# Two-step graph block with attention: the flip and the weight product of the second step moved to other slots and banks

### What does this kernel compute?

```python
# block 0, on h = relu(layernorm(x))
for n in range(2):
    q = Xa @ W1.T @ W2.T ; k = Xa @ W3.T
    probs = softmax(q @ k.T)
    A = probs * (in the smallest set of largest entries that reaches 0.9) ; A = A / A.sum(-1)
    Xf = R @ Xf                      # R = row-normalised (adj + eye)
    Xa = A @ Xa
    Z = Z + Xf @ U1[n].T + Xa @ U2[n].T
x = x + layernorm(h + Z) * ln_g + ln_b
# block 1, on h = relu(layernorm(x))
Wh = h @ W
e = leaky_relu(Wh @ a_src + (Wh @ a_dst).T, 0.2)
out = x + softmax(where(adj > 0 or eye, e, -9e15)) @ Wh
```

### Which lines change?

`flip` moves from slot 8 to slot 6 and is copied to the first half of `xn`, not to `xn_t`. `wh` moves from slot 11 to slot 8 and from the ring of `ps_tp` to the fourth bank of `ps_lg`, so its semaphores are those of the side banks. The first logits of a pair go from slot 9 to slot 10 in the second step. In both steps the sums of the second tile are scaled at slot 3 in place of slot 4. What overwrites `xn` waits for `wh`, or at the end for `dst`.

```diff
+        flip_t = xn[:, 0:2, :].rearrange("p k d -> p (k d)")
...
-        SIDE = {"norm": ps_lg[:, 0, 0:512], "out": ps_lg[:, 0, 512:CH], "flip": ps_lg[:, 1, 0:512]}
+        SIDE = {"norm": ps_lg[:, 0, 0:512], "out": ps_lg[:, 0, 512:CH], "flip": ps_lg[:, 1, 0:512],
+                "wh": ps_lg[:, 1, 512:CH]}
...
+            if g >= 3 and n == 1 and s == 6:
+                yield ("flip", G - 3, 0)
             if 2 <= g < NP + 2 and s == 7:
                 yield ("out", G - 2, 0)
...
             if g >= 3 and n == 1 and s == 8:
-                yield ("flip", G - 3, 0)
-            if g >= 3 and n == 1 and s == 11:
                 yield ("wh", G - 3, 0)
...
             def store_wh(f):
-                sp.wait_ge(tp_out, ring["wh", NP + f, 0] + 1)
+                sp.wait_ge(side_out, side["wh", NP + f, 0] + 1)
...
-            sp.wait_ge(side_full, side["norm", 2 * NP - 1, 0] + 1)
+            sp.wait_ge(tp_full, ring["dst", 2 * NP - 1, 0] + 1)
...
                 if G and j == 0:
                     act.wait_ge(side_full, side["norm", G - 1, 0] + 1)
+                    if G - 2 >= NP:
+                        act.wait_ge(side_full, side["wh", G - 2, 0] + 1)
...
-                sc.copy(xn_t[:, 0:256], SIDE["flip"][:, 0:256]).then_inc(side_out, 1)
+                sc.copy(flip_t, SIDE["flip"][:, 0:256]).then_inc(side_out, 1)
...
             def wh_out(G):
-                use, f = ring["wh", G, 0], G % NP
-                bank = ps_tp[:, use % 2, 0:2 * D + 4].rearrange("p (j c) -> p j c", j=2)
-                act.wait_ge(tp_full, use + 1)
+                f = G % NP
+                bank = SIDE["wh"][:, 0:2 * D + 4].rearrange("p (j c) -> p j c", j=2)
+                act.wait_ge(side_full, side["wh", G, 0] + 1)
                 sc.copy(h2_new if f < NP - 1 else xa_nat[:, 2 * f:2 * f + 2, 0:D], bank[:, :, 0:D])
-                sc.copy(ends[:, 2 * f:2 * f + 2, :], bank[:, :, D:D + 2]).then_inc(tp_out, 1)
+                sc.copy(ends[:, 2 * f:2 * f + 2, :], bank[:, :, D:D + 2]).then_inc(side_out, 1)
...
-                        if s == 4 and 2 <= g < NP + 2:
+                        if s == 3 and 2 <= g < NP + 2:
                             sums_out(2 * (G - 2) + 1)
...
             def wh(G):
-                bank = free_bank(ring["wh", G, 0])
+                bank = side_bank("wh", G, 1, G % NP + 3)
                 pe.wait_ge(side_out, side["flip", G, 0] + 1)
                 for j in range(2):
-                    mm = t_.matmul(bank[:, (D + 2) * j:(D + 2) * j + D + 2], xn_t[:, P * j:P * j + P], gw_sb[:],
+                    mm = t_.matmul(bank[:, (D + 2) * j:(D + 2) * j + D + 2], flip_t[:, P * j:P * j + P], gw_sb[:],
                                    start=True, stop=True)
-                mm.then_inc(tp_full, 1)
+                mm.then_inc(side_full, 1)
...
-                        if g + 2 < NP and s == 9:
+                        if g + 2 < NP and s == 9 + n:
                             logits(n, g + 2, 0, 0)
```

More of the change, by code:

```diff
@@ L1655, in dst @@
                 pe.wait_ge(wa_wide_ready, 1)
-                t_.matmul(bank[:, 0:256], wa_wide, xn_t[:, 0:256], start=True, stop=True).then_inc(tp_full, 1)
+                t_.matmul(bank[:, 0:256], wa_wide, flip_t, start=True, stop=True).then_inc(tp_full, 1)
             def q_rows(G):
```

### What did one profiled run look like?

How to read it: one execution, slowest core, us unless ns; L and a number is a source line. 1 busy time by engine, 2 the same in 40 slices (tenths; PEclk the granted TensorE clock), 3 DMA queues, 4 the chain that set the end, 5 groups by cost and what they waited for, 6 DMA issues and landing times.

```text
span 2509.8 us, 44091 instructions
## 1 busy us (share of the span) xinstructions
PE 2014.0 (80%) x15407; PEld 1759.6 (70%) x15407; DVE 2078.4 (83%) x4074; ACT 1777.8 (71%) x2595; POOL 824.6 (33%) x1545
## 2 busy tenths in 40 slices
PE   6389999999999993588877786866588872999998
PEld 3168888888888981377766575755477872988888
DVE  5799999999889804988799888888988835999996
ACT  3867887788778527899877787877489522666665
POOL 3144344434434202546433352522354301111110
PEclk9589999999999996799988898988799885999999
DMA  3012222222222340022332333323133346544551
GB/s 96 4 54 92 97 95 93 93 97 95 93 92 93 99 145 4 22 75 89 79 77 46 73 79 79 79 60 78 40 80 92 77 92 208 196 180 179 190 195 53
DMA packets 77102, 235.87 MB, mean 94 GB/s; under 512 B 11424, under 2 KB 56352, under 8 KB 56352
## 3 DMA queue, kind: packets, MB, share of 16 engines
q1 hardware_dynamic: 76080, 232.50, 31.2%
q10 hardware_dynamic: 752, 0.16, 0.0%
HBM read 220.30 MB, written 12.34 MB: 93 GB/s over the span
## 4 chain that ended last, share of the span: by engine, by line
PE 30%; DVE 27%; ACT 14%; issue 12%; DVEq 9%; DMA 3%; ACTq 3%; POOLq 1%; SPq 0%; POOL 0%
PE ps_lg L1528 5%; PE ps_r L1588 4%; DVEq L1438 4%; PE ps_r L1603 4%; PE ps_tp L1578 4%; DVE cand L1182 4%; PE ps_a L1603 4%; DVE e_ring L1083 4%; DVE e_ring L1428 4%; PE ps_a L1588 3%; DVE w_buf L1175 3%; ACT unread L781 3%; ACT at_ring L853 2%; ACT e_ring L751 2%; DVEq L1244 2%
## 5 line engine op out<-in xcount | busy, mean ns | idle before, releaser
L853 ACT COPY at_ring<-ps_tp 128x512 f32<-128x512 f32 x512 | 290.7, 580 | 318.5 <-PE ps_tp L1578 314.3
L1528 PE MATMUL ps_lg<-k_t,q_cur 64*128 64x512 f32 x1024 | 298.4, 707 | 256.6 <-DVE e_ring L1083 216.0
L781 ACT ACTIVATE unread<-e_ring,minus,rate 128x4096 uint8<-128x4096 f32 x108 | 410.6, 3802 | 4.6
L1528 PEld LDWEIGHTS ps_lg<-k_t,q_cur 64*128 64x128 f32 x1024 | 101.4, 210 | 360.9 <-DVE e_ring L1083 224.2
L580 POOL TENSOR_SCALAR tgt<-zrow 128x1 f32<-128x1 f32 x64 | 162.9, 2545 | 554.0 <-ACT e_ring L751 435.4
L1182 DVE MAX8 cand<-w_buf 128x8 f32<-128x256 f32 x1024 | 339.9, 409 | 0.1
L1578 PE MATMUL ps_tp<-ident,e_ring 128*128 128x128 f32 x1728 | 273.9, 283 | 63.7 <-ACT at_ring L853 63.7
L1083 DVE TENSOR_SCALAR_CACHE_REDUCE e_ring<-ps_lg 128x2048 f32<-128x2048 f32 x108 | 247.5, 2291 | 82.5 <-PE ps_lg L1528 79.5
L1578 PEld LDWEIGHTS ps_tp<-ident,e_ring 128*128 128x128 f32 x1728 | 204.1, 145 | 133.2 <-ACT at_ring L853 76.4
L1175 DVE SCALAR_TENSOR_TENSOR w_buf<-e_ring,hi 128x4096 f32<-128x4096 f32 x54 | 242.1, 4482 | 37.4 <-ACT hi L844 30.3
L1301 DVE SCALAR_TENSOR_TENSOR e_ring<-e_ring,vst 128x4096 f32<-128x4096 f32 x43 | 191.3, 4482 | 20.8 <-issue 20.8
(11 more groups left out here) (361 smaller groups left out, 4843.4 us busy)
## 6 DMA issues: line engine op xcount, KB each, us to landing
adj_ring<-in_adjt SPq DMA_DIRECT2D x128, 1024.0 KB, 5.3
e_ring<-in_adj SPq DMA_DIRECT2D x16, 2048.0 KB, 8.4
adj_ring<-in_adj SPq DMA_DIRECT2D x16, 2048.0 KB, 8.2
q_cur<-q_scratch SPq DMA_DIRECT2D x64, 64.0 KB, 2.5
e_ring<-in_x SPq DMA_DIRECT2D x4, 512.0 KB, 6.7
z_scratch<-z_out SPq DMA_DIRECT2D x16, 128.0 KB, 2.0
k_t<-z_scratch SPq DMA_DIRECT2D x16, 128.0 KB, 2.1
k_t<-in_x SPq DMA_DIRECT2D x16, 128.0 KB, 2.2
```

The costliest lines, as they stand in the source:

```text
L781: sc.activation(unread[:], exps_of(T), (ACT.Relu, ACT.Sign)[kind], bias=minus1[:], scale=rate[:, k:k + 1], accum_out=sums[:, k, kind:kind ...
L853: sc.copy(at_ring[:, i % 4, :], ps_tp[:, use % 2, :]).then_inc(tp_out, 1)
L1528: mm = t_.matmul(ps_lg[:, u, 512 * c:512 * c + 512], q_cur[rows, g % 2, P * j:P * j + P], k_t[rows, col:col + 512], start=True, stop=True)
```

### How long did it take before?

| what | value |
|---|---|
| time, median of 3 | 2511.77 us (2509.28 to 2511.9) |
| profiled execution, its own time | 2511.56 us |
| span of the profiled execution | 2509.8 us |
| TensorE matmul busy | 2014.0 us (80%) |
| TensorE weight load busy | 1759.6 us (70%) |
| VectorE busy | 2078.4 us (83%) |
| ScalarE busy | 1777.8 us (71%) |
| GpSimd busy | 824.6 us (33%) |
| mean granted TensorE clock | 0.918 |

### What was expected?

VectorE was taken to set the pace in the second attention step; 19 us from its logit waits plus 6 from the tail made 25 us off 2511.8, so 2487 us, between 2475 and 2502.

### What happened to the run time?

New time over old: 0.9885, so faster.

| | before | after |
|---|---|---|
| time, median | 2511.43 us (2509.28 to 2511.9, 4 runs) | 2480.9 us (2478.11 to 2482.29, 4 runs) |
| ratio, 95% interval | | 0.9885 [0.9874, 0.9897] |
| span of the profiled execution | 2509.8 us | 2479.4 us |
| TensorE matmul busy | 2014.0 us | 1989.6 us |
| VectorE busy | 2078.4 us | 2078.4 us |

The kernel is 30.5 us faster, 1.15%. No engine has less to do: VectorE is busy for the same 2078.4 us, and TensorE for 24 us less with the same 15407 matmuls, more of them at the full clock.

A forecast was written before the change was run, and what follows sets the result against it.

The forecast's parts named there:

- Where the gain would come from: Second attention step: time can be saved only in VectorE's 5 logit waits (26.6 us, 1150 to 2120 us) and the tail.
- How such a wait arises: Slot 11: TensorE stands 0.87 us before the weight product, 3.55 us before the next transposes, whose copy follows ScalarE's long probe.
- Bank and slot: Weight product in its own bank at slot 8: both TensorE waits go, and logits VectorE lacks come 4 to 5 us sooner.
- how much ScalarE would take back: ScalarE nearly full in such stages; its threshold ends some waits instead, so 18 to 20 of 26.6 us come back.
- The tail: Behind the last full stage: the store after the weight product can leave 6.9 us sooner; 6 us of it counted.
- The sums at slot 3: Scaling the second tile's sums at slot 3 only reorders ScalarE; put at zero.
- The strongest way to the other side: Flip at slot 6 awaits VectorE's rectified rows, holding TensorE about 2.3 us in 13 stages: about 2517 us; slower 0.05.

### Why was the prediction right, and which terms were off?

The main cause of the measured 30.5 us: before the change the weight product of the second step stood at slot 11, where its place in the ring of two banks made TensorE's next transposes wait for a copy that ScalarE made only behind a 3.8 us probe, and VectorE, which sets the pace, then lacked logits five times in the step. The change takes the product out of that place. By the lengths of the stages this is worth 26.2 us, and with only that probe moved behind the copies, and the product left at slot 11 in its ring, the kernel already took 2487.76 us against 2507.47, with VectorE's waits for logits down from 26.6 to 1.0 us.

- *Where the gain would come from.* Forecast: from those five waits and the tail, and nowhere else. Right as to the gain: VectorE is as busy as before (2078.4 us), the five stages give 26.2 us and the tail 8.3, and all the rest together took 4.1 us back.
- *How such a wait arises.* Forecast: TensorE stands 0.87 us before the product and 3.55 us behind it, so the logits come 4 to 5 us late. Right in kind, with a part not named: behind the 3.55 us the granted clock was 0.50, the lower of its two levels, and the work of slot 12 took 4.49 us, against 2.37 us at full clock after the change. The two stands and the clock (0.87 + 3.55 + 2.12 = 6.54 us) cover the 5.25 us that VectorE waited in this stage and the 1.10 us by which the logits were ahead of it after the change. The Trainium skill has these two levels, 1.2 GHz at first and after idling and 2.4 GHz when busy, in "TensorE: Matmul & The Clock Gate", section "Part 1: The HAM clock gate"; the trace agrees, with 0.50 behind the stand of 3.55 us and 1.00 in the same work after the change, where TensorE had stood 0.87 us.
- *Bank and slot.* Forecast: the bank of its own and slot 8 take the waits away, as one. The bank was idle: with the product at slot 8 and still in the ring the kernel took 2479.37 us, a ratio of 0.9885, that of the whole change. There its copy stands ahead of the second tile's probes. The separate bank brought nothing measurable on top of the new slots; whether it would have done at slot 11 is not known.
- *The step that failed: how much ScalarE would take back.* Forecast: only 18 to 20 of the 26.6 us, because its threshold would end some of the waits instead. VectorE's waits for the threshold from 1150 to 2120 us went from 2.2 us to 3.0 only; ScalarE's copies were among what TensorE had delayed (its waits for transposes fell from 168.3 to 151.3 us in that stretch), so it seems to have moved forward too; no run tests that reading. Nor was it nearly full: in one of the five stages it was busy for 53.6 of 60.7 us before the change. The term was 26.2, not 19.
- *What was not forecast: a small store that meets a branch.* The change also moves the store of 256 single values, and in one stage it now was issued less than 0.1 us after VectorE stopped at a branch. VectorE stood 10.0 us there in place of 4.35, and the stage grew from 73.0 to 78.6 us. With that store moved behind the branch the stand was 4.25 us and the stage 72.8. This took back 5.6 us. In that stand a packet of an instruction queue starts, 2.4 us after the stop before the change and 5.0 us with the small store in the way. In three other stages this store met the same branch, the stand stayed at 2.1 us, and no such packet started in it. How the store delays the packet was not seen. The Trainium skill says in "Runtime: NRT & Kernel Launch", section "Instruction fetch mechanics", that a taken branch to code outside what is loaded forces a DMA fetch before execution goes on; the trace agrees, with VectorE standing 4.35 us around such a packet in the kernel before.
- *The tail.* Forecast 6 us, since the store behind the product leaves three slots, 6.9 us, sooner. Measured 8.3 us in the pair of profiles, and 7.8 us with the new slots in the tail alone (2499.69 against 2507.47 us). Right in kind, a little low: the store left the chain of work that ended last altogether, and what now ends the wait for the load is the store of the rows.
- *The sums at slot 3.* Forecast zero. With them alone the ratio was 0.9996 [0.9986, 1.0005]. Right.
- *The strongest way to the other side*, TensorE held by the flip at slot 6 in 13 stages, did not happen: no stage of the second step grew by more than 0.9 us but the one with the branch.

The sum of 25 us was low by 5.4 us, against 30.4 between the two profiles: the waits gave 7.2 us more than the 19 forecast and the tail 2.3 more than 6, while the branch took 5.6 back; other stages cost 1.1, and the first step and the attention layer gave the last 2.6.

### What carries over to other kernels?

A small product that shares a ring of buffers with a stream should stand where the consumer's copies aren't queued behind long work: here moving it by three slots, or the long work by one, took the waits away with the ring still shared. Sum up only those waits of the pacing engine that the delay really ends, but then count them in full: the engine that seems next in line may itself have been held by the same delay. When a store moves, look at what it now meets; here the same store lengthened the stand at a branch by 5.7 us in one stage, and in three others by nothing that counts.

### What did the runs show of the hardware?

VectorE's stand at a branch in one stage was 4.2 to 4.5 us in the five kernels whose small store (256 values of 4 bytes) was issued elsewhere, and 10.0 and 10.3 us in the two where it was issued within 0.6 us of VectorE's stop. In both, the instruction packet in that stand started 4.5 to 5.0 us after the stop, against 2.4 to 2.7 us in the five others. A short stand of TensorE (3.55 us) was followed by half clock for the next 4.5 us, which cost 2.1 us more.
